# Product-key experts: each token's scatter matmul on its own half of the PE array's rows, with 32 columns

## Chip, core and metric

One NeuronCore of one Trainium2 chip runs the whole program. The metric is the device time of one launch in microseconds (us), as the median of several runs. All inputs and outputs lie in device memory; nothing is computed on the host.

## What is computed

A block of two layers on 4096 tokens of 256 features: cross attention, product-key experts, cross attention with rotary embedding and mask, routed experts. The change touches the product-key experts alone:

```
xn   = rmsnorm(layernorm(x)) * norm_w
q    = xn @ w_q.T                                    # 8 heads, two halves of 128
s1,i1 = top_k(q[...,0,:] . keys[:, :, 0], 8)         # of 64 keys per head
s2,i2 = top_k(q[...,1,:] . keys[:, :, 1], 8)
fs,pk = top_k(s1[:,None] + s2[None,:], 8)            # 8 of the 64 pairs per head
fi    = (i1*64 + i2)[pk]                             # 64 experts of 4096 per token
out   = sum over (head, k) of gelu(xn . expert_down[fi]) * relu(fs) * expert_up[fi]
```

## The kernel before

The experts aren't gathered. For a pair of tiles (128 + 128 tokens; 16 pairs, PAIRS) the kernel works out gelu(xn . expert_down) for all 4096 experts, multiplies it by a weight per (expert, token) that is zero where the token didn't choose the expert, and multiplies the product by all of expert_up. Expert e sits at row e // 32 and column e % 32 (NF = 32), so the 4096 experts are 128 partitions by 32 columns.

The weights come from a scatter by matmul. The 64 selections (8 heads by 8) of a token stand in 64 partitions. `selections` (L850) transposes the selections of a pair of tiles, so that partitions 0 to 63 hold those of the tokens of the first tile and partitions 64 to 127 those of the second, and token t of either tile is one position on the free axis. `expand` (L1060, VectorE, called DVE in the profile) builds for 16 positions (TG) at a time `rows` (one-hot of 128 for the expert's row; L1075) and `cols` (one-hot for the column times the weight, in two float16 parts, a high and a low one; L1073 and L1080). The columns of the second tile are moved up by 32 (L1055), so `cols` is 64 wide: a selection of the first tile has its one in columns 0 to 31, one of the second in 32 to 63. One matmul of `weights` (L834) with `rows` of a position (128 partitions by 128) as the stationary operand and `cols` (128 by 64) as the moving one gives the weights of both tokens at once. A second one adds the low part: 2 matmuls for each of 128 positions, 256 in a pair of tiles, 4096 in all.

`ps_w` has two PSUM banks. A group g of 8 positions (TB) fills one bank, two groups make a step k of 16 positions, and the banks alternate. `weigh` (L1084) multiplies a group's bank into `hid` (L1091), in place.

The order of the work is written out by hand, the same on each engine. On TensorE (PE), `step(m)` (L859) does for each of 8 values of k: `weights` of pair m (32 matmuls), then two groups of `hidden` (L819, 24 matmuls of 256 columns) and a quarter of `similarities` (L803, 3 matmuls of 512 columns) of pair m + 1. Then come `turn` (L790, 8 transposes) of pair m + 2 and `outputs` (L844, 128 float32 matmul instructions of 256 columns) of pair m. Into the last fifth of `outputs` the 4 transposes of `selections` of pair m + 1 are put (L846). The last pair has no `hidden` or `similarities` beside it: its loop (L895) has `weights` alone.

On DVE, `step(m)` (L1114) does `norm` of pair m + 2, `expand(m, 0)`, and for each k `expand(m, k + 1)` and `weigh(m, k)`; at k = 6 `finish` of pair m - 1 (L1101 on). Then it does `winners(m + 1)` (L991), which finds the selections of the next pair with MAX8 and FIND_INDEX8 and ends with L1055, and `split`. ScalarE (ACT) copies `hidden` out of PSUM through gelu (L927) and copies the transposed selections (L934). Three semaphores tie PE and DVE: `one_hot` (a step expanded), `w_ready` (a group's weights are in PSUM) and `weighted` (a group is multiplied in, so its bank is free). A group waits for the one two before it:

```
if not (isinstance(n, int) and n < 2):
    pe.wait_ge(weighted, n - 1)
```

Pairs 2 to 13 run in a hardware loop of two pairs a turn (L891 on PE, L1159 on DVE, L960 on ACT).

Of the kernel before, what the change touches and what calls it, by code (L numbers as in the profile page):

```python
# [13 lines left out]
F16 = mybir.dt.float16  # L14
I32 = mybir.dt.int32
U32 = mybir.dt.uint32
ALU = mybir.AluOpType
# [3 lines left out]
P = 128  # L21
D = 256
# [11 lines left out]
PH, NKEYS, TOPK = 8, 64, 8  # L34
# [572 lines left out]
KH = PH * TOPK  # L607
NF = 32
PARTS = 2
SEL = 2 + PARTS  # L610
PAIRS = TILES // 2
WS = 2.0 ** 15
YS, DS = 2.0 ** 11, 2.0 ** 14
TG = 16
TB = 8
# [23 lines left out]
def product_key_experts(nc, x_in, x_out, mv, pk, up_d, ident_d, identh_d, iota8_d, iota_d, also=()):  # L639
# [12 lines left out]
    with ExitStack() as ctx:  # L652
        def sb(name, shape, dt=F32):
            return ctx.enter_context(nc.sbuf_tensor("pe_" + name, shape, dt))

        def sem(name):
            return ctx.enter_context(nc.semaphore("pe_" + name))

        def ps(name, shape, dt=F32):
            return ctx.enter_context(nc.psum_tensor("pe_" + name, shape, dt))  # L660

        NS = 2 * PH
        T2 = 2 * P
        NB = P // TB
        NG = P // TG
        BPG = NB // NG
# [8 lines left out]
        hid, nw, wq, kT, raw = pk.hid, pk.nw, pk.wq, pk.kT, pk.raw  # L675
# [12 lines left out]
        HS = 2 * PH  # L688
# [4 lines left out]
        ab, abf = sb("ab", [P, 2, HS, TOPK], U32), sb("abf", [P, 2, HS, TOPK], BF16)  # L693
        hit = sb("hit", [P, 2, HS, TOPK, TOPK], BF16)
        ij = sb("ij", [P, 2, HS, TOPK])
        far, col = sb("far", [P, HS, TOPK]), sb("col", [P, HS, TOPK])
        w = sb("w", [P, HS, TOPK])
        w_max, w_inv = sb("w_max", [P, 2]), sb("w_inv", [P, 2])
        w_unit = sb("w_unit", [P, 2, 2])
# [2 lines left out]

        iota = sb("iota", [P, P // 2, 2], F16)
        rows = sb("rows", [P, 2, TG, P], F16)
        eq = sb("eq", [P, TG, 2 * NF], F16)
        cols = sb("cols", [P, 2, PARTS, TG, 2 * NF], F16)
        xr, xo = sb("xr", [P, 2, D]), sb("xo", [P, 2, D])
        st, ag = sb("st", [P, 2, 6]), sb("ag", [P, 2, 2])
        ps_h, ps_w, ps_o = ps("ps_h", [P, 2, 2, T2]), ps("ps_w", [P, 2, 2 * NF, TB]), ps("ps_o", [P, 2, D])
        ps_s, ps_t = ps("ps_s", [P, 2, BANK]), ps("ps_t", [P, DC, T2])  # L710
        ps_sel = ps_t[:].rearrange("p c t -> p (c t)").bitcast(F16)[:, 0:SEL * P].rearrange("p (k t) -> p k t", k=SEL)

# [8 lines left out]
        chain, sel_ready, selT_ready, selT_copied = (sem(n) for n in ("chain", "sel_ready", "selT_ready", "selT_copied"))  # L721
        h_ready, hid_ready, one_hot, eq_ready, w_ready, weighted = (sem(n) for n in (
            "h_ready", "hid_ready", "one_hot", "eq_ready", "w_ready", "weighted"))
        out_ready, summed, stats = sem("out_ready"), sem("summed"), sem("stats")
        scale_dve, scale_act = row_scale(nc, ctx, mv, scale, True, "pe_ln")
        STEPS = 14
        block = ctx.enter_context(nc.Block())

        def pair_of(ap, m):
# [40 lines left out]
        def _(pe):  # L770
            pe.wait_ge(pk.keys_loaded, 48)
            for c in range(DC):
                if c:
                    pe.wait_ge(fold_copied, c)
                for s in range(NS):
                    last = pe.matmul(ps_s[:, s // PH, (s % PH) * NKEYS:(s % PH + 1) * NKEYS],
                                     wq[:, s, c * P:(c + 1) * P], kT[:, s, :], start=True, stop=True)
# [42 lines left out]
                                             start=(c == 0 and n == 0), stop=(c == DC - 1 and n == 2))  # L820
                last.then_inc(h_ready, 1)

            def weights(m, g):

                n = m * NB + g
                if g % BPG == 0:
                    pe.wait_ge(one_hot, m * NG + g // BPG + 1)
                if not (isinstance(n, int) and n < 2):
                    pe.wait_ge(weighted, n - 1)
                buf = (g // BPG) % 2  # L830
                for t in range(TB):
                    at = (g % BPG) * TB + t
                    for k in range(PARTS):
                        last = pe.matmul(ps_w[:, g % 2, :, t], rows[:, buf, at, :], cols[:, buf, k, at, :],  # L834
                                         start=(k == 0), stop=(k == PARTS - 1))
                last.then_inc(w_ready, 1)

            def outputs(m, p, between=None):
# [20 lines left out]
            def step(m, p, turns=True):  # L859

                for k in range(NG):
                    for b in range(BPG):
                        weights(m, k * BPG + b)
                    for g in range(k * HG // NG, (k + 1) * HG // NG):
                        hidden(m + 1, 1 - p, g)
                    similarities(m + 1, 1 - p, k * 2 // NG, k % 4)
                if turns:
                    turn(m + 2)
                outputs(m, p, between=lambda: selections(m + 1))
# [4 lines left out]
            for k in range(2):  # L874
                last = pe.transpose(ps_o[0:1, 0, k * P:(k + 1) * P], peaks[:, k:k + 1], ident[:])
# [16 lines left out]
                for p in range(2):  # L892
                    step(mm * 2 + p, p)
            step(PAIRS - 2, 0, turns=False)
            for g in range(NB):  # L895
                weights(PAIRS - 1, g)
            outputs(PAIRS - 1, 1)

        @block.scalar
        def _(act):  # L900
# [14 lines left out]
            def similarities(m, q):  # L915
                i = m * 2 + q
                act.wait_ge(s_ready, i + 1)
                if not (isinstance(m, int) and m == 0):
                    act.wait_ge(chain, (m - 1) * STEPS + 3)
                act.activation(sim[:, q].rearrange("p s k -> p (s k)"), ps_s[:].rearrange("p g n -> p (g n)"),  # L920
# [45 lines left out]
        def _(dve):  # L966
# [24 lines left out]
            def winners(m, p):  # L991

                n = [0]

                def settle(ins):
                    n[0] += 1
                    ins.then_inc(chain, 1)
                    dve.wait_ge(chain, m * STEPS + n[0])
                    dve.nop(nofuse=True)

                for q in range(2):
                    dve.wait_ge(sim_ready, m * 2 + q + 1)
                    dve.nop(nofuse=True)
                    for s in range(NS):
                        last = dve.max(top[:, q * NS + s, :], sim[:, q, s, :])
                    settle(last)
                    for s in range(NS):
                        last = dve.max_index(topi[:, q * NS + s, :], top[:, q * NS + s, :], sim[:, q, s, :])
# [3 lines left out]
                for h in range(HS):  # L1012
                    last = dve.max(best[:, h, :], grid[:, h].rearrange("p a b -> p (a b)"))
                settle(last)
                for h in range(HS):
                    last = dve.max_index(bi[:, h, :], best[:, h, :], grid[:, h].rearrange("p a b -> p (a b)"))
# [14 lines left out]
                def kind(k):  # L1031
                    return sel[:, k].rearrange("p q (h k) -> p (q h) k", h=PH)
# [17 lines left out]
                settle(dve.tensor_scalar(far[:], ij[:, 1], float(NF), None, ALU.is_ge))  # L1050

                dve.scalar_tensor_tensor(kind(0), ij[:, 0], 2.0, far[:], ALU.mult, ALU.add)
                settle(dve.scalar_tensor_tensor(col[:], far[:], -float(NF), ij[:, 1], ALU.mult, ALU.add))
                for q in range(2):
                    last = dve.tensor_scalar(kind(1)[:, q * PH:(q + 1) * PH], col[:, q * PH:(q + 1) * PH],  # L1055
                                             float(NF * q), None, ALU.add)
                last.then_inc(sel_ready, 1)
                assert n[0] == STEPS, n[0]

            def expand(m, k):  # L1060

                if k == 0:
                    dve.wait_ge(selT_copied, m + 1)
                buf = k % 2
                if not (isinstance(m, int) and m == 0 and k < 2):
                    dve.wait_ge(w_ready, m * NB + (k - 1) * BPG)
                    dve.wait_ge(one_hot, m * NG + k)
                elif k == 1:
                    dve.wait_ge(one_hot, 1)
                at = slice(k * TG, (k + 1) * TG)  # L1070
                narrow, wide = [P, TG, NF, 2], [P, TG, P // 2, 2]
                halves = eq[:].rearrange("p t (a b) -> p t a b", b=2)
                dve.tensor_tensor(halves, selT[:, 1, at].unsqueeze(2).broadcast_to(narrow),  # L1073
                                  iota[:, 0:NF].unsqueeze(1).broadcast_to(narrow), ALU.is_equal).then_inc(eq_ready, 1)
                dve.tensor_tensor(rows[:, buf].rearrange("p t (a b) -> p t a b", b=2),  # L1075
                                  selT[:, 0, at].unsqueeze(2).broadcast_to(wide),
                                  iota[:].unsqueeze(1).broadcast_to(wide), ALU.is_equal)
                dve.wait_ge(eq_ready, m * NG + k + 1)
                for part in range(PARTS):
                    last = dve.tensor_tensor(cols[:, buf, part].rearrange("p t (a b) -> p t a b", b=2), halves,  # L1080
                                             selT[:, 2 + part, at].unsqueeze(2).broadcast_to(narrow), ALU.mult)
                last.then_inc(one_hot, 1)

            def weigh(m, p, k):  # L1084

                if k == 0:
                    dve.wait_ge(hid_ready, m * HG + HG)
                for g in range(k * BPG, (k + 1) * BPG):
                    dve.wait_ge(w_ready, m * NB + g + 1)
                    v = hid[:, p].rearrange("p f (q t) -> p q f t", q=2)[:, :, :, g * TB:(g + 1) * TB]  # L1090
                    dve.tensor_tensor(v, v, ps_w[:, g % 2].rearrange("p (q f) t -> p q f t", q=2),  # L1091
                                      ALU.mult).then_inc(weighted, 1)

            def finish(m, p):

# [54 lines left out]
            for c in range(DC):  # L1150
                dve.wait_ge(hi_ready, c + 2)
                last = dve.scalar_tensor_tensor(down_lo[:, c].rearrange("p f r -> p (f r)"), raw[:, c], to_fit[:, c:c + 1],  # L1152
                                                down_hi[:, c].rearrange("p f r -> p (f r)"), ALU.mult, ALU.subtract)
# [442 lines left out]
```

## Time and profile before

| | us |
|---|---|
| median of 3 runs | 1967.64 (1963.47 to 1967.98) |
| the profiled execution's own time | 1959.81 |
| span of the profile, first to last instruction | 1957.9 |
| PE busy | 1794.0 (92%) |
| DVE busy | 1518.8 (78%) |
| ACT busy | 528.2 (27%) |
| mean granted TensorE clock | 0.950 |

The span is that of one execution, which took 1.9 us more than its span. The weights matmuls (L834) run from 374.7 to 1451 us of it. Engines work beside each other, so busy times don't add up; only what an engine does while another waits for it reaches the end. A PE matmul's duration in the profile is longer than its distance to the next one, since matmuls overlap in the array: for a sum, the distance between starts counts.

### The profile page before, as it was taken

To read this page: it belongs to the slowest core of one execution; us is meant where nothing else is said; L and a number is where in the kernel's file an instruction comes from. 1 tells how busy PE (TensorE), PEld (TensorE's weight loads), DVE (VectorE), ACT (ScalarE), POOL (GpSimd) and SP (SyncE) were. 2 spreads that over 40 slices of the span, in tenths; PEclk is the share of its full clock that TensorE was granted. 3 is DMA by queue.
4 is the path that set the end of the run, shared out by engine and by line. 5 is a ranking of instruction groups with operands and counts; after the bars stand their busy time and mean duration, and the time that the engine had idled before them with its cause. 6 is when DMAs were issued, how large, how long until landed. Compare 5 with 4: busy or idle time off the path is not lost. (4 is left out here: it accounts for less than half of the span.)

```text
span 1957.9 us, 39779 instructions
## 1 busy us (share of the span) xinstructions
PE 1794.0 (92%) x13836; PEld 1545.8 (79%) x13836; DVE 1518.8 (78%) x5071; ACT 528.2 (27%) x916; POOL 137.7 (7%) x182
## 2 busy tenths in 40 slices
PE   4999995899999999999999999999976999998676
PEld 2888884788888888888888888888864888887544
DVE  5777766888988888898898888889865788885433
ACT  1444443323112212212211221221201444443121
POOL 2000000000000000000000000000003111110524
PEclk7999996899999999999999999999998999997588
DMA  8111115900000000000000000000002122220131
GB/s 277 47 53 51 48 41 133 70 5 18 1 17 18 2 17 17 14 6 18 18 1 18 18 2 18 17 12 1 12 12 71 46 86 81 75 66 22 71 107 54
DMA packets 66542, 81.37 MB, mean 42 GB/s; under 512 B 16059, under 2 KB 57989, under 8 KB 65878
## 3 DMA queue, kind: packets, MB, share of 16 engines
q1 hardware_dynamic: 54518, 58.27, 11.8%
q0 software_dynamic: 7712, 16.88, 2.9%
q10 hardware_dynamic: 4160, 4.19, 0.7%
q8 instruction: 96, 1.57, 0.3%
q14 instruction: 56, 0.46, 0.1%
HBM read 59.05 MB, written 25.30 MB: 43 GB/s over the span
## 5 line engine op out<-in xcount | busy, mean ns | idle before, releaser
L844 PE MATMUL pe_ps_o<-pe_up,pb_hid 128*128 128x256 f32 x2048 | 448.1, 379 | 1.9 <-DVE pb_hid L1091 1.9
L844 PEld LDWEIGHTS pe_ps_o<-pe_up,pb_hid 128*128 128x128 f32 x2048 | 386.8, 190 | 53.6 <-DVE pb_hid L1091 2.1
L927 ACT ACTIVATE pb_hid<-pe_ps_h,pe_back 128x512 f32<-128x512 f32 x256 | 175.8, 687 | 507.8 <-PE pe_ps_h L819 507.8
L819 PE MATMUL pe_ps_h<-pe_x_hi,pe_down_hi 128*128 128x256 f16 x1024 | 284.2, 278 | 4.6 <-issue 3.6
L834 PEld LDWEIGHTS pe_ps_w<-pe_cols,pe_rows 128*128 128x128 f16 x4096 | 241.9, 124 | 55.1 <-issue 15.2
L819 PE MATMUL pe_ps_h<-pe_x_lo,pe_down_hi 128*128 128x256 f16 x1024 | 280.7, 274 | 0.0
L819 PE MATMUL pe_ps_h<-pe_x_hi,pe_down_lo 128*128 128x256 f16 x1024 | 280.7, 274 | 0.0
L834 PE MATMUL pe_ps_w<-pe_cols,pe_rows 128*128 128x64 f16 x4096 | 253.4, 248 | 25.5 <-DVE pe_cols L1080 13.1
L1091 DVE TENSOR_TENSOR pb_hid<-pb_hid,pe_ps_w 128x512 f32<-128x512 f32 x256 | 172.4, 685 | 73.8 <-PE pe_ps_w L834 73.5
L362 PEld LDWEIGHTS a_ps_v<-a_vals_bd,a_pT 128*128 128x128 f32 x1280 | 184.8, 190 | 30.7 <-issue 2.1
L362 PE MATMUL a_ps_v<-a_vals_bd,a_pT 128*128 (+1 forms) x1280 | 190.1, 279 | 0.2
L547 DVE TENSOR_REDUCE a_mx<-a_ps_s 128x4 f32<-128x308 f32 x256 | 121.5, 475 | 74.7 <-PE a_ps_s L338 73.3
L338 PE MATMUL a_ps_s<-a_keys_bd,a_qT 128*128 (+1 forms) x512 | 176.4, 427 | 1.9 <-DVE a_pr L549 1.5
L1080 DVE TENSOR_TENSOR pe_cols<-pe_eq,pe_selT 128x1024 f16<-128x1024 f16 x256 | 164.5, 683 | 0.0
L1075 DVE TENSOR_TENSOR pe_rows<-pe_selT,pe_iota 128x2048 f16<-128x2048 f16 x128 | 155.8, 1217 | 0.0
L438 ACT ACTIVATE a_pr<-a_pr 128x616 f32<-128x616 f32 x128 | 91.8, 717 | 232.4 <-DVE a_pr L549 232.4
L549 DVE TENSOR_TENSOR a_pr<-a_ps_s,a_mx 128x308 f32<-128x308 f32 x256 | 122.4, 478 | 8.8
L819 PEld LDWEIGHTS pe_ps_h<-pe_x_lo,pe_down_hi 128*128 128x128 f16 x1024 | 104.1, 102 | 14.6 <-issue 3.8
L819 PEld LDWEIGHTS pe_ps_h<-pe_x_hi,pe_down_hi 128*128 128x128 f16 x1024 | 104.1, 102 | 12.3 <-DVE pe_down_lo L1152 0.8
L819 PEld LDWEIGHTS pe_ps_h<-pe_x_hi,pe_down_lo 128*128 128x128 f16 x1024 | 100.8, 98 | 12.3
L433 ACT ACTIVATE a_pT<-a_ps_t 128x384 f32<-128x384 f32 (+1 forms) x256 | 102.5, 427 | 15.4 <-PE a_ps_t L348 15.2
L934 ACT ACTIVATE pe_selT<-pe_ps_t 128x1024 f16<-128x1024 f16 x16 | 16.4, 1024 | 326.6 <-PE pe_ps_t L856 326.6
(210 smaller groups left out, 2367.8 us busy)
## 6 DMA issues: line engine op xcount, KB each, us to landing
slots_d<-in_blank SPq DMA_DIRECT2D x1, 4160.0 KB, 66.2
re_taken<-slots_d SPq DMA_DIRECT2D x8, 520.0 KB, 7.3
a_x_all<-in_x ACTq DMA_DIRECT2D x4, 1024.0 KB, 14.5
a_xr<-in_x SPq DMA_DIRECT2D x32, 128.0 KB, 2.1
a_xa<-in_x POOLq DMA_DIRECT2D x32, 128.0 KB, 2.3
pb_hid<-in_down SPq DMA_DIRECT2D x1, 4096.0 KB, 18.9
x<-a_xo SPq DMA_DIRECT2D x32, 128.0 KB, 1.7
pe_x<-x SPq DMA_DIRECT2D x16, 256.0 KB, 3.0
```

The source lines that it names most:

```text
L338: pe.matmul(bank, qT[:, p, k // 2, :], keys_bd[:, k // 2, j // TPB, (k % 2) * GRP:(k % 2 + 1) * GRP, :], start=(mask is None), stop=True). ...
L362: last = pe.matmul(ps_v[:, u * VW:(u + 1) * VW], pT[:, k % 2, c - GROUPS[k % 2], :], vals_bd[:, i // TPB, u * UC + c, :], start=(c == 0), ...
L433: act.activation(pT[:, k % 2, 0:n], ps_t[:, k % 2, 0:n], ACT.Copy).then_inc(pT_copied, 1)
L547: dve.tensor_reduce(mx[:, p, k], s, AX.X, ALU.max).then_inc(max_ready, 1)
L549: dve.tensor_tensor(to, s, mx[:, p, k].unsqueeze(2).broadcast_to([P, GRP, SK]), ALU.subtract).then_inc(sub_ready, 1)
L819: last = pe.matmul(ps_h[:, g % 2, j, :], w_part[:, c, f, :], x_part[:, p, c, :], start=(c == 0 and n == 0), stop=(c == DC - 1 and n == 2))
L834: last = pe.matmul(ps_w[:, g % 2, :, t], rows[:, buf, at, :], cols[:, buf, k, at, :], start=(k == 0), stop=(k == PARTS - 1))
L844: last = pe.matmul(ps_o[:, q, :], hid[:, p, f, q * P:(q + 1) * P], up[:, f, :], start=(f == 0), stop=(f == NF - 1))
L927: act.activation(hid[:, p, 2 * g:2 * g + 2, :], ps_h[:, g % 2], ACT.Gelu, scale=back[:, 0:1]).then_inc(hid_ready, 1)
L1075: dve.tensor_tensor(rows[:, buf].rearrange("p t (a b) -> p t a b", b=2), selT[:, 0, at].unsqueeze(2).broadcast_to(wide), iota[:].unsqueeze ...
L1080: last = dve.tensor_tensor(cols[:, buf, part].rearrange("p t (a b) -> p t a b", b=2), halves, selT[:, 2 + part, at].unsqueeze(2).broadcast ...
L1091: dve.tensor_tensor(v, v, ps_w[:, g % 2].rearrange("p (q f) t -> p q f t", q=2), ALU.mult).then_inc(weighted, 1)
```

## The change

Each matmul of `weights` becomes two, one on partitions 0 to 63 (token of the first tile) and one on partitions 64 to 127 (token of the second tile), with 32 columns each. The first writes to bank 0 of `ps_w`, the second to bank 1. So the 64-wide `cols` and `eq` become 32 wide, and nothing has to be moved up by 32. A step k of 16 positions is one unit: its 64 matmuls fill both banks, and they wait until both banks of the step before are multiplied in. `weigh` still has two instructions of 128 x 512 elements, now one for each tile, and both wait for the whole step. `PARTS` is 2, `KH` 64, `TG` 16.

```diff
-            def weights(m, g):
-                n = m * NB + g
-                if g % BPG == 0:
-                    pe.wait_ge(one_hot, m * NG + g // BPG + 1)
-                if not (isinstance(n, int) and n < 2):
-                    pe.wait_ge(weighted, n - 1)
-                buf = (g // BPG) % 2
-                for t in range(TB):
-                    at = (g % BPG) * TB + t
-                    for k in range(PARTS):
-                        last = pe.matmul(ps_w[:, g % 2, :, t], rows[:, buf, at, :], cols[:, buf, k, at, :],
-                                         start=(k == 0), stop=(k == PARTS - 1))
+            def weights(m, k):
+                pe.wait_ge(one_hot, m * NG + k + 1)
+                if not (isinstance(m, int) and m == 0 and k == 0):
+                    pe.wait_ge(weighted, m * NB + 2 * k)
+                for t in range(TG):
+                    for part in range(PARTS):
+                        for q in range(2):
+                            half = slice(q * KH, (q + 1) * KH)
+                            last = pe.matmul(ps_w[:, q, :, t], rows[half, k % 2, t, :], cols[half, k % 2, part, t, :],
+                                             start=(part == 0), stop=(part == PARTS - 1))
                 last.then_inc(w_ready, 1)
...
-        eq = sb("eq", [P, TG, 2 * NF], F16)
-        cols = sb("cols", [P, 2, PARTS, TG, 2 * NF], F16)
+        eq = sb("eq", [P, TG, NF], F16)
+        cols = sb("cols", [P, 2, PARTS, TG, NF], F16)
...
-                settle(dve.scalar_tensor_tensor(col[:], far[:], -float(NF), ij[:, 1], ALU.mult, ALU.add))
-                for q in range(2):
-                    last = dve.tensor_scalar(kind(1)[:, q * PH:(q + 1) * PH], col[:, q * PH:(q + 1) * PH],
-                                             float(NF * q), None, ALU.add)
-                last.then_inc(sel_ready, 1)
+                dve.scalar_tensor_tensor(kind(1), far[:], -float(NF), ij[:, 1], ALU.mult, ALU.add).then_inc(sel_ready, 1)
...
-                    dve.wait_ge(w_ready, m * NB + (k - 1) * BPG)
+                    dve.wait_ge(w_ready, m * NG + k - 1)
...
-                for g in range(k * BPG, (k + 1) * BPG):
-                    dve.wait_ge(w_ready, m * NB + g + 1)
-                    v = hid[:, p].rearrange("p f (q t) -> p q f t", q=2)[:, :, :, g * TB:(g + 1) * TB]
-                    dve.tensor_tensor(v, v, ps_w[:, g % 2].rearrange("p (q f) t -> p q f t", q=2),
-                                      ALU.mult).then_inc(weighted, 1)
+                dve.wait_ge(w_ready, m * NG + k + 1)
+                for q in range(2):
+                    v = hid[:, p, :, q * P + k * TG:q * P + (k + 1) * TG]
+                    dve.tensor_tensor(v, v, ps_w[:, q], ALU.mult).then_inc(weighted, 1)
```

`eq` (L1073) and both instructions of `cols` (L1080) write 128 x 512 instead of 128 x 1024 elements; `rows` stays as it is.

## Rows read from the trace of the kernel before

**Rows 1.** The page, busy time by engine, and the slices of the span

```profile
PE 1794.0 (92%) x13836; PEld 1545.8 (79%) x13836; DVE 1518.8 (78%) x5071; ACT 528.2 (27%) x916; POOL 137.7 (7%) x182
...
PEclk7999996899999999999999999999998999997588
```

**Rows 2.** Busy times and granted clock of four stretches (columns in the first line)

```profile
core 0: us, PE busy (x) PEld busy (x) DVE busy (x) ACT busy (x) POOL busy (x), PEclk, DMA share, GB/s
...
374.00:1429.00 1055.00, 1040.66 (x9186) 908.80 (x9187) 927.69 (x3376) 226.68 (x313) 0.00 (x0) 1.00 0.06 13
1429.00:1455.00 26.00, 15.20 (x198) 13.93 (x196) 24.00 (x40) 0.00 (x0) 0.00 (x0) 0.87 0.07 21
...
1798.00:1842.00 44.00, 40.99 (x198) 40.40 (x197) 22.68 (x95) 11.36 (x20) 15.91 (x16) 0.50 0.14 49
...
309.00:330.00 21.00, 7.05 (x32) 6.21 (x31) 8.33 (x26) 6.66 (x8) 0.00 (x0) 0.50 0.28 102
```

**Rows 3.** Waits from 374 to 1464 us: total us, times, longest

```profile
DVE pb_hid L1091 <- PE pe_ps_w L834: 73.5, 170, 3.5
...
PE pe_ps_w L834 <- DVE pe_cols L1080: 13.1, 6, 4.6
```

**Rows 4.** Timeline of part of a pair: start, us, engine, line, count

```profile
899.77 1.53 PE L834 MATMUL pe_ps_w<-pe_cols,pe_rows 128*128 128x64 f16 x24
...
901.57 0.27 PE L819 MATMUL pe_ps_h<-pe_x_lo,pe_down_hi 128*128 128x256 f16 x1
...
901.68 0.27 PE L819 MATMUL pe_ps_h<-pe_x_hi,pe_down_lo 128*128 128x256 f16 x1
...
903.75 0.38 PE L803 MATMUL pe_ps_s<-pe_fold_hi,pe_x_hi 128*128 128x512 f16 x1
...
903.97 0.38 PE L803 MATMUL pe_ps_s<-pe_fold_hi,pe_x_lo 128*128 128x512 f16 x1
...
904.84 20.45 PE L844 MATMUL pe_ps_o<-pe_up,pb_hid 128*128 128x256 f32 x94
```

**Rows 5.** Timeline, bursts of short matmuls elsewhere

```profile
927.77 0.40 PE L856 MATMUL pe_ps_t<-pe_identh,pe_sel 128*128 128x128 f16 x4
...
1839.21 3.42 PE L1302 MATMUL re_ps_h<-rd_wr,re_yT 128*128 128x8 f32 x16
...
326.00 0.58 PE L878 MATMUL pe_ps_o<-pe_most,pe_one_row 1*128 1x2 f32 x2 [2.09 <-DVE pe_most L1137]
```

**Rows 6.** Groups of instructions of the page, and one line's (last row)

```profile
L834 PE MATMUL pe_ps_w<-pe_cols,pe_rows 128*128 128x64 f16 x4096 | 253.4, 248 | 25.5 <-DVE pe_cols L1080 13.1
...
L1080 DVE TENSOR_TENSOR pe_cols<-pe_eq,pe_selT 128x1024 f16<-128x1024 f16 x256 | 164.5, 683 | 0.0
...
L1048 DVE TENSOR_TENSOR pe_hit<-pe_hit x16: 424/424/426, 364.9 to 1413.8; 128x512 bf16<-128x512 bf16 x16
```

**Rows 7.** Timeline, end of the winners and a turn of the loop

```profile
927.03 0.28 DVE L1053 SCALAR_TENSOR_TENSOR pe_col<-pe_far,pe_ij 128x128 f32<-128x128 f32 x1
927.42 0.29 DVE L1055 TENSOR_SCALAR pe_sel<-pe_col 128x64 f16<-128x64 f32 x2
...
930.80 0.74 DVE L987 TENSOR_SCALAR pe_y<-pe_x,mv,pe_scale 128x256 f32<-128x256 f32 x2 [2.49 <-issue]
...
934.62 1.96 PE L834 MATMUL pe_ps_w<-pe_cols,pe_rows 128*128 128x64 f16 x32 [1.64 <-DVE pe_cols L1080]
```

**Rows 8.** Timeline of the last pair

```profile
1432.04 1.27 DVE L1091 TENSOR_TENSOR pb_hid<-pb_hid,pe_ps_w 128x512 f32<-128x512 f32 x2
1432.83 1.80 PEld L834 LDWEIGHTS pe_ps_w<-pe_cols,pe_rows 128*128 128x128 f16 x32 [2.34 <-DVE pe_cols L1080]
1432.86 1.95 PE L834 MATMUL pe_ps_w<-pe_cols,pe_rows 128*128 128x64 f16 x32 [2.19 <-DVE pb_hid L1091]
...
1436.18 1.27 DVE L1091 TENSOR_TENSOR pb_hid<-pb_hid,pe_ps_w 128x512 f32<-128x512 f32 x2
```

More of the change, by code:

```diff
@@ L695, in product_key_experts @@
         ij = sb("ij", [P, 2, HS, TOPK])
-        far, col = sb("far", [P, HS, TOPK]), sb("col", [P, HS, TOPK])
+        far = sb("far", [P, HS, TOPK])
         w = sb("w", [P, HS, TOPK])
@@ L704, in product_key_experts @@
         rows = sb("rows", [P, 2, TG, P], F16)
-        eq = sb("eq", [P, TG, 2 * NF], F16)
-        cols = sb("cols", [P, 2, PARTS, TG, 2 * NF], F16)
+        eq = sb("eq", [P, TG, NF], F16)
+        cols = sb("cols", [P, 2, PARTS, TG, NF], F16)
         xr, xo = sb("xr", [P, 2, D]), sb("xo", [P, 2, D])
         st, ag = sb("st", [P, 2, 6]), sb("ag", [P, 2, 2])
-        ps_h, ps_w, ps_o = ps("ps_h", [P, 2, 2, T2]), ps("ps_w", [P, 2, 2 * NF, TB]), ps("ps_o", [P, 2, D])
+        ps_h, ps_w, ps_o = ps("ps_h", [P, 2, 2, T2]), ps("ps_w", [P, 2, NF, TG]), ps("ps_o", [P, 2, D])
         ps_s, ps_t = ps("ps_s", [P, 2, BANK]), ps("ps_t", [P, DC, T2])
@@ L725, in product_key_experts @@
         scale_dve, scale_act = row_scale(nc, ctx, mv, scale, True, "pe_ln")
-        STEPS = 14
+        STEPS = 13
         block = ctx.enter_context(nc.Block())
@@ L861, in step @@
                 for k in range(NG):
-                    for b in range(BPG):
-                        weights(m, k * BPG + b)
+                    weights(m, k)
                     for g in range(k * HG // NG, (k + 1) * HG // NG):
@@ L894, in _ @@
             step(PAIRS - 2, 0, turns=False)
-            for g in range(NB):
-                weights(PAIRS - 1, g)
+            for k in range(NG):
+                weights(PAIRS - 1, k)
             outputs(PAIRS - 1, 1)
@@ L1070, in expand @@
                 at = slice(k * TG, (k + 1) * TG)
-                narrow, wide = [P, TG, NF, 2], [P, TG, P // 2, 2]
+                narrow, wide = [P, TG, NF // 2, 2], [P, TG, P // 2, 2]
                 halves = eq[:].rearrange("p t (a b) -> p t a b", b=2)
                 dve.tensor_tensor(halves, selT[:, 1, at].unsqueeze(2).broadcast_to(narrow),
-                                  iota[:, 0:NF].unsqueeze(1).broadcast_to(narrow), ALU.is_equal).then_inc(eq_ready, 1)
+                                  iota[:, 0:NF // 2].unsqueeze(1).broadcast_to(narrow), ALU.is_equal).then_inc(eq_ready, 1)
                 dve.tensor_tensor(rows[:, buf].rearrange("p t (a b) -> p t a b", b=2),
```

## Prediction

> **What bounds the kernel now.** I read the busy shares first: PE 92%, DVE 78% over the whole span, and the granted clock at its upper level (2.4 GHz, printed as 9) in nearly every slice [rows 1]. A share over the whole span doesn't tell the bound of the stage, so next I cut out the stage that the change touches. From 374 to 1429 us, which is 15 of the 16 pairs, PE is busy for 1040.7 of 1055 us at clock 1.00, and DVE for 927.7 [rows 2]. DVE waits 73.5 us for the weights matmuls in 170 places, while PE waits 13.1 us for `cols` in 6 places [rows 3]. So PE sets the pace and DVE follows.
>
> The timeline confirms it by a sum of distances between starts. 24 matmuls of L834 take 1.53 us, the last of them 0.248 long, so they stand (1.53 - 0.248) / 23 = 0.0558 us apart [rows 4, 6]; `hidden` stands 0.109 apart, `similarities` 0.215, and `outputs` (20.45 - 0.379) / 93 = 0.216 [rows 4]. A pair is then 256 x 0.0558 = 14.3, 192 x 0.109 = 20.9, 24 x 0.215 = 5.2, 128 x 0.216 = 27.7 and about 1.1 for the transposes: 69.2 us. Fifteen pairs make 1038 of the 1055 us; the rest is waits and a few us at half clock at the beginning. Only the last pair differs: there PE has the weights alone and DVE is busy for 24 of 26 us [rows 2], so DVE is the bound.
>
> **What limits one scatter matmul.** It streams 64 columns, yet it stands as far from the next one as the f16 transposes L856, which stream 128: (0.40 - 0.22) / 3 = 0.06 [rows 5]. The router's L1302 streams only 8 columns, and 16 of them take 3.42 us, 0.20 each, at clock 0.50 [rows 5, 2]. So short matmuls are spaced by the load of their 128-column stationary operand, and not by the moving columns: halving the moving width from 64 to 32 gains nothing. Nor does a stationary operand of fewer rows load faster, as far as rows can tell: L878, of a single row, has its second matmul some 0.22 us after its first at clock 0.50, no less than L1302's 0.20 with 128 rows [rows 5, 2]. The change loads 128 columns twice where it loaded them once: 8192 loads for 4096. Everything hangs on whether a load into rows 0 to 63 and one into rows 64 to 127 go on at the same time.
>
> **The parts and their prices.**
>
> *Twice as many matmuls.* No row shows two halves of the array. The bounds are 0.0558 us for two (loads fully side by side) and 0.1116 for two (one after the other). Side by side adds nothing; in series adds 15 x 256 x 0.0558 = 214 us to the pairs that PE bounds. I take side by side. The two matmuls share no rows of the array, no partitions of SBUF and no PSUM bank, and the spacing is set by a load and not by the issue of instructions: the matmul after a burst's first load starts 0.03 us behind it [rows 8], so a load and a matmul can leave within half a spacing. The Trainium skill (TensorEngine Tiling (Array Packing), Key Properties) says that different tiles can run LdWeights and Matmul in parallel; by it this term would be zero too. No run of the kernel before shows that.
>
> *Going from the whole array to halves and back.* In 15 pairs there are 8 steps with `hidden` behind each, so 15 x 16 = 240 crossings. The trace has none. Nothing may be lost, which is the lower end, and I see no reason for a gain. At worst the array runs empty: a matmul of `hidden` is in it for 0.27 us at a spacing of 0.109 [rows 4], a tail of 0.16, and the first matmul starts 0.03 behind its load [rows 8], together 0.19 us or 240 x 0.19 = 46 us. I take a load's lag and one load spacing, 0.03 + 0.056 = 0.086 us, since the loads for the other shape can perhaps not be hidden behind the last matmul but the tail may still drain behind them: +20.6 us. The same page states that a change of tiling mode, though not of the tile, drains TensorE. By that rule the upper end would hold, some 2007 us; it speaks against this change, and nothing in the trace can test it.
>
> *DVE, beside PE.* `eq` and two `cols` fall from 0.683 to the 0.424 of a two-byte 128 x 512 operation [rows 6]: 3 x 0.26 = 0.77 us an `expand`, 99 us in all 128. In the 15 pairs almost all of it lies beside PE, which would only be waited for longer. The two `weigh` instructions keep their 512 elements each.
>
> *DVE where it is the path.* (a) In the last pair bursts begin every 4.14 us, as `weigh` does (1432.04, 1436.18) [rows 8]: six periods lose 0.77 and the first about 0.5, -5.1 us. (b) At the 5 turns of the loop after the first that show it, DVE comes back from its branch late and PE waits 1.64 us for `cols` [rows 7]; there `expand` 0 is shorter by 0.77. (c) Both `weigh` instructions now follow the last matmul of a step, so `winners` starts one of them later, +0.6. L1055 goes and `sel_ready` comes at the end of L1053: from 927.71 to 927.31, -0.4 [rows 7]. PE waits for `selections` in every pair, so 10 pairs get +0.2, and the 5 turns 0.2 - 0.77. That is +2.0 and -2.8. (d) Before the first weights PE waits for the same chain: -0.77 - 0.4 = -1.1. Sum of (a) to (d): -7.0 us.
>
> *The new wait.* `weights` of step k + 1 needs both `weigh` instructions of step k, where it had one bank in reserve. In 15 pairs 24 matmuls of `hidden` and 3 of `similarities` lie between, 24 x 0.109 + 3 x 0.215 = 3.3 us, and `weigh` takes 1.27 [rows 8] plus some 0.25 for signals: hidden. Were DVE behind by more than 1.7 us this cover would be gone and every us of lateness would reach PE; but DVE now has 0.77 us less for each step. In the last pair the burst (1.8 us and 0.25) runs beside the `expand` after the next, about 2.3: hidden, closely. DMA queues carry nothing of this, and SP, POOL and ACT do what they did.
>
> **The sum.** 0 + 20.6 - 7.0 = +13.6 us. Against the profiled execution (1957.9 of span, 1959.8 in all) that is 1973.4; it ran 7.8 below the median of the runs, 1967.64, so on the median's footing the forecast is 1981 us, +0.7%. With its unknown crossing cost between 0.03 and 0.19 us the case spans 1968 to 2006.
>
> **The rivals.**
>
> 1. *Crossings are free (the other side, faster).* Loads go side by side and the next shape's load is hidden as any load is today. For it: no gap is seen between L834 and L819 now, and matmuls of f32 and f16 follow each other without one [rows 4]. Against: those all use the whole array. Then -7.0 us: 1961. It decides below 0.03 us a crossing, where 240 x 0.03 eats up the 7.
>
> 2. *Loads in series.* The load path serves one load at a time, whatever rows it goes to. For it: the spacing now is exactly a load's, and a single row loads no faster. Against: the operands share nothing. Then +214, the last pair's period is 64 x 0.0558 + 0.25 + 1.27 = 5.1 instead of 4.14 us, +7, (b) to (d) -1.9, crossings +20.6: +240, 2208 us (2187 to 2233 by the crossings).
>
> 3. *Half side by side.* Loads overlap in part, or issue takes 0.04 us for each pair of load and matmul: two in 0.084 instead of 0.056. Then +107 + 20.6 - 7 = +121, 2088 us; anywhere between 2015 and 2150 with the overlap.
>
> 4. *DVE becomes the bound, or the change does nothing.* DVE only gets shorter, so this would need the wait above to bite. I give it no chance of its own.
>
> **Chances.** The forecast 0.42, rival 1 0.32, rival 2 0.16, rival 3 0.10. The likeliest is 1981, its own range 1968 to 2006. About 0.3% (6 us) is what a measurement of this kernel can tell from no change. Rival 1 lies just beyond it, so I count 0.24 of its 0.32 as faster and 0.08 as the same; of the forecast 0.08 falls within and 0.34 above. Faster 0.24, same 0.16, slower 0.34 + 0.26 = 0.60. The range begins under rival 1, at 1955, and reaches to 2110, into rival 3; left out are rival 2 and the upper part of rival 3, together 2 in 10.
>
> **What the profile after would show.** Loads side by side: a burst of 64 matmuls of L834's successor in about 1.8 us, and a stage from first to last weights about as long as now; in series, 3.6 us and PE's share of the stage near 99% with DVE's falling towards 70%. Crossings: a gap or a longer distance of 0.03 to 0.19 us between the last `similarities` and the first scatter matmul, and again before the first `hidden`. The DVE terms: `cols` at 0.42 us, bursts of the last pair every 3.4 us instead of 4.14, `selections` waited for 0.2 us longer. The prediction is wrong if a burst takes clearly more than 2 us, if the crossing costs over 0.2 us, or if the clock, now 1.00 in the stage, falls because half of the array's rows idle in each matmul.

## The result and the profile after

The changed kernel takes 1884.95 us (median of 4 runs, 1882.76 to 1888.77), the kernel before 1965.56 beside it: a ratio of 0.959, 95% interval 0.957 to 0.962. It is 4.1% faster; forecast were 1981 us and, for the faster rival, 1961. The profiled execution took 1888.8 us, its span is 1886.9, 71.0 shorter than before.

The page of the changed kernel, first parts, and two of its groups (columns as in [rows 1] and [rows 6]):

```profile
PE 1719.3 (91%) x17932; PEld 1439.3 (76%) x17932; DVE 1405.2 (74%) x5039; ACT 528.1 (28%) x916; POOL 137.7 (7%) x182
...
PEclk7999996889999999999999999999888999997588
...
L1084 DVE TENSOR_TENSOR pb_hid<-pb_hid,pe_ps_w 128x512 f32<-128x512 f32 x256 | 164.4, 683 | 113.5 <-PE pe_ps_w L832 113.0
...
L832 PE MATMUL pe_ps_w<-pe_cols,pe_rows 64*128 64x32 f16 x8192 | 148.0, 193 | 24.0 <-DVE pb_hid L1084 11.1
```

PE has 4096 matmuls more and is busy 75 us less. The clock is as before but for two stretches: pair 0, where from 380 to 384 us it was 0.50 (0.98 before), and the last pair, where it was 0.63 (0.89 before). The timeline of the changed kernel shows where the time goes: a burst of the scatter matmuls in the first pair with what follows it, two bursts of a later pair, and a burst's first two matmuls alone.

```profile
386.31 1.11 PE L832 MATMUL pe_ps_w<-pe_cols,pe_rows 64*128 64x32 f16 x64
387.35 0.28 PE L819 MATMUL pe_ps_h<-pe_x_hi,pe_down_hi 128*128 128x256 f16 x1
...
543.05 1.11 PE L832 MATMUL pe_ps_w<-pe_cols,pe_rows 64*128 64x32 f16 x64
...
547.15 0.38 PE L803 MATMUL pe_ps_s<-pe_fold_lo,pe_x_hi 128*128 128x512 f16 x1
547.46 1.11 PE L832 MATMUL pe_ps_w<-pe_cols,pe_rows 64*128 64x32 f16 x64
```

```profile
547.46 0.20 PE L832 MATMUL pe_ps_w<-pe_cols,pe_rows 64*128 64x32 f16 x2
```

Two matmuls of the two halves, about 0.19 us long each, are over in 0.20: they start 0.003 to 0.004 us apart. The 64 of a burst take 1.11 - 0.19 = 0.92 us from first start to last, so two stand 0.92 / 31.5 = 0.0292 from the next two. The forecast was 0.0558 for two. Each burst now has two crossings: the first half-row matmul starts 0.31 us behind the last L803 instead of 0.215 (+0.096), and the first `hidden` 0.12 behind the last half-row one (387.35 - 386.31 - 0.92). Without a crossing that last distance would be the 0.03 of the matmul itself, so it is +0.09. A step of k takes 547.46 - 543.05 = 4.41 us (the middle one of all steps 4.413), before 5.054. Over 120 steps that is -76.9 us.

The waits of the changed kernel, 374 to 1395 us, against [rows 3]:

```profile
DVE pb_hid L1084 <- PE pe_ps_w L832: 113.0, 103, 8.3
...
PE pe_ps_w L832 <- DVE pb_hid L1084: 11.1, 7, 2.2
PEld pe_ps_t L854 <- DVE pe_sel L1050: 8.6, 15, 0.8
...
PE pe_ps_w L832 <- issue: 5.2, 1, 5.2
PE pe_ps_h L819 <- issue: 4.9, 1, 4.9
PE pe_ps_w L832 <- DVE pe_cols L1073: 3.9, 5, 0.9
...
PE pe_ps_t L854 <- DVE pe_sel L1050: 2.8, 9, 0.4
```

The first row rises from 73.5 us: DVE has more slack. The second is where the new wait would show. Its 7 cases are those of the last pair, where the kernel before had 12.5 us in 7 cases; it costs none of the other 15 pairs anything. The two issue rows are new, 10.1 us. In the last pair bursts begin 3.36 us apart, as `weigh` does, though each takes 1.89 us at the lower clock:

```profile
1365.05 1.89 PE L832 MATMUL pe_ps_w<-pe_cols,pe_rows 64*128 64x32 f16 x64 [1.47 <-DVE pb_hid L1084]
...
1368.41 1.89 PE L832 MATMUL pe_ps_w<-pe_cols,pe_rows 64*128 64x32 f16 x64 [1.47 <-DVE pb_hid L1084]
```

From its first weights matmul to its last the last pair took 29.9 us before and takes 24.4. Sum: -76.9 (steps) - 5.4 (last pair) + 10.1 (issue gaps) = -72.2, beside the 71.0 of the spans. The rest is small terms of both signs, such as the turns of the loop and the lower clock behind the gaps.

### The profile page after: what moved, and what is told of

Same layout as the page of the kernel before. It is cut to its first block and busy times, and to the rows that moved or that the text cites. A ratio compares the mean times of both kernels' runs of the same rounds, so it can differ in the third digit from the quotient of the medians.

```text
span 1886.9 us, 47701 instructions
## 1 busy us (share of the span) xinstructions
PE 1719.3 (91%) x17932; PEld 1439.3 (76%) x17932; DVE 1405.2 (74%) x5039; ACT 528.1 (28%) x916; POOL 137.7 (7%) x182
## 3 DMA queue, kind: packets, MB, share of 16 engines
q10 hardware_dynamic: 4160, 4.19, 0.7%
## 5 line engine op out<-in xcount | busy, mean ns | idle before, releaser
L819 PE MATMUL pe_ps_h<-pe_x_hi,pe_down_hi 128*128 128x256 f16 x1024 | 282.5, 276 | 4.3 <-issue 3.3
L819 PE MATMUL pe_ps_h<-pe_x_hi,pe_down_lo 128*128 128x256 f16 x1024 | 281.1, 274 | 4.9 <-issue 4.9
L819 PE MATMUL pe_ps_h<-pe_x_lo,pe_down_hi 128*128 128x256 f16 x1024 | 281.2, 275 | 0.0
L1084 DVE TENSOR_TENSOR pb_hid<-pb_hid,pe_ps_w 128x512 f32<-128x512 f32 x256 | 164.4, 683 | 113.5 <-PE pe_ps_w L832 113.0
L832 PEld LDWEIGHTS pe_ps_w<-pe_cols,pe_rows 64*128 64x128 f16 x8192 | 132.7, 97 | 74.9 <-issue 74.5
L832 PE MATMUL pe_ps_w<-pe_cols,pe_rows 64*128 64x32 f16 x8192 | 148.0, 193 | 24.0 <-DVE pb_hid L1084 11.1
L819 PEld LDWEIGHTS pe_ps_h<-pe_x_hi,pe_down_hi 128*128 128x128 f16 x1024 | 100.6, 98 | 18.5 <-ACT pb_hid L924 1.2
L819 PEld LDWEIGHTS pe_ps_h<-pe_x_hi,pe_down_lo 128*128 128x128 f16 x1024 | 100.9, 99 | 17.7 <-issue 5.3
L819 PEld LDWEIGHTS pe_ps_h<-pe_x_lo,pe_down_hi 128*128 128x128 f16 x1024 | 101.0, 99 | 14.3 <-issue 3.5
L931 ACT ACTIVATE pe_selT<-pe_ps_t 128x1024 f16<-128x1024 f16 x16 | 16.4, 1024 | 328.5 <-PE pe_ps_t L854 328.5
L348 PE MATMUL a_ps_t<-a_ident,a_pr 128*128 128x128 f32 x640 | 101.2, 273 | 0.0
```

The source lines that it names most:

```text
L348: last = pe.transpose(ps_t[:, k % 2, c - GROUPS[k % 2], :], pr[:, p, k // 2, c * P:(c + 1) * P], ident[:])
L819: last = pe.matmul(ps_h[:, g % 2, j, :], w_part[:, c, f, :], x_part[:, p, c, :], start=(c == 0 and n == 0), stop=(c == DC - 1 and n == 2))
L832: last = pe.matmul(ps_w[:, q, :, t], rows[half, k % 2, t, :], cols[half, k % 2, part, t, :], start=(part == 0), stop=(part == PARTS - 1))
L1084: dve.tensor_tensor(v, v, ps_w[:, q], ALU.mult).then_inc(weighted, 1)
```

## The experiments

All are compared with the kernel before on their own chip (1963 to 1964 us). Why two matmuls need 0.029 us came first. Three kernels asked whether rows, loads or moving columns set the distance.

**e1: neighbours on the same half.**

```diff
-                for t in range(TG):
-                    for part in range(PARTS):
-                        for q in range(2):
+                for q in range(2):
+                    for t in range(TG):
+                        for part in range(PARTS):
```

> The changed kernel with its 64 matmuls of a step in another order: the 32 of the first half of the rows, then the 32 of the second, so neighbours share the same half. Theory R (a load's time goes by the rows it fills, so 64 rows take half of 128, and the two halves load side by side): each matmul stands about 0.029 us from the next, a burst takes 1.85 us instead of 0.94, and the time rises by 120 x 0.9 = some 110 us to about 1995. Rival S (loads are served one after the other whatever the half, each in a quarter of the old time): 0.0146 us apart, burst and time unchanged, about 1885. Rival C (a load always takes the 0.056 us that its 128 columns took, and the halves hide it): 0.056 apart, burst 3.6 us, about 2205.

Measured: 1992.1 us, ratio 1.014 (1.012 to 1.016). A burst in its timeline:

```profile
562.91 1.94 PE L832 MATMUL pe_ps_w<-pe_cols,pe_rows 64*128 64x32 f16 x64
```

(1.94 - 0.19) / 63 = 0.028 a matmul (0.029 within each half; around the change of halves some stand closer), and 64 of them one after the other. Rivals S and C are out: in the changed kernel the two halves do hide each other, and this is worth 107 us. Theory R stands after this run, but so does any theory in which one matmul of this form takes 0.029. The edit also puts neighbours into the same PSUM bank, so a change of bank could be what lets two start together. The bursts of e3 and e10 below speak against it: their 17th matmul goes to the other bank on the same rows, and it starts 0.029 and 0.025 us behind the 16th, like any other, and never sooner. No run alternates banks at every matmul on the same rows.

**e2: 16 moving columns, half rows.** Each matmul of the changed kernel gets `few = slice(part * 16, part * 16 + 16)` as its columns, in `cols` and in `ps_w`, so half of each part's weights is left out.

> The changed kernel with 16 instead of 32 moving columns in each matmul (the high part writes columns 0 to 15, the low part 16 to 31; so half of each part's weights is left out). Theory R (loads set the distance): two matmuls still take 0.029 us, burst 0.94, time within 0.5% of the changed kernel. Rival M (moving columns set it: 64 gave 0.056 and 32 give 0.029): two matmuls in 0.015 to 0.02, burst 0.6 us or less, time lower by 120 x 0.35 = some 40 us.

Measured: 1870.4 us in one run. Timeline:

```profile
538.30 0.97 PE L833 MATMUL pe_ps_w<-pe_cols,pe_rows 64*128 64x16 f16 x64
```

Two matmuls went from 0.0292 to (0.97 - 0.17) / 31.5 = 0.0254. Neither theory had that: fewer columns help, but not by half. This suggests some floor near 0.025.

**e3: all 128 rows, 32 moving columns, in the kernel before.** Each half of the columns lacks one of the two parts.

```diff
-                        last = pe.matmul(ps_w[:, g % 2, :, t], rows[:, buf, at, :], cols[:, buf, k, at, :],
-                                         start=(k == 0), stop=(k == PARTS - 1))
+                        few = slice(k * NF, (k + 1) * NF)
+                        last = pe.matmul(ps_w[:, g % 2, few, t], rows[:, buf, at, :], cols[:, buf, k, at, few],
+                                         start=True, stop=True)
```

> The kernel before, all 128 rows in each matmul, with 32 instead of 64 moving columns (the high part writes columns 0 to 31 and the low part 32 to 63; each half of the columns lacks the other part). Theory R: the distance stays 0.056 us, burst 1.8 us, time as before, about 1965. Rival M: the distance falls to 0.029, burst 0.95 us, time lower by 120 x 0.85 = some 100 us.

Measured: 1885.7 us in one run, as fast as the changed kernel without any half rows:

```profile
532.08 1.10 PE L835 MATMUL pe_ps_w<-pe_cols,pe_rows 128*128 128x32 f16 x32
```

(1.10 - 0.19) / 31 = 0.029 us for a matmul that loads 128 rows by 128 columns. That ends theory R, and with it the step of the prediction on which all hung: a load doesn't take 0.056 us, and the distance follows the moving columns. 32 columns more cost 0.0266 us, 0.83 ns each; at 2.4 GHz that is two cycles a column. But `hidden` streams 256 columns in 0.109 [rows 4], one cycle each. What differs is where they are written: L834 writes every eighth element of its bank (`ps_w[:, g % 2, :, t]`; L832 of the changed kernel every sixteenth), L819 and L856 write neighbours.

**e5: the kernel before, columns written side by side.**

```diff
-ps("ps_w", [P, 2, 2 * NF, TB])
+ps("ps_w", [P, 2, TB, 2 * NF])
...
-pe.matmul(ps_w[:, g % 2, :, t], rows[:, buf, at, :], cols[:, buf, k, at, :],
+pe.matmul(ps_w[:, g % 2, t, :], rows[:, buf, at, :], cols[:, buf, k, at, :],
...
-ps_w[:, g % 2].rearrange("p (q f) t -> p q f t", q=2)
+ps_w[:, g % 2].rearrange("p t (q f) -> p q f t", q=2)
```

> The kernel before with nothing changed but the order of ps_w in its PSUM bank: a matmul writes its 64 columns to 64 neighbouring elements instead of every eighth, and the weigh instruction reads them across. The runs so far have 64 columns at 0.056 us and 32 columns at 0.029, with 128 rows too, while the transposes L856 (128 columns, written side by side) also take 0.056. Theory W (a column written apart from its neighbour costs two array cycles, one written beside it costs one): 64 columns fall to about 0.029 us, burst 0.95 instead of 1.76, time lower by 120 x 0.85 = 100 us less what VectorE then holds back: 1865 to 1905. Rival M (matmuls this short cost two cycles a column or the load, whatever they write): 0.056 and 1965 as before. If VectorE reads PSUM slower across, weigh shows it (0.685 us now).

Measured: 1888.1 us, ratio 0.962 (0.960 to 0.964). A burst, and the waits and busy times of its stage:

```profile
532.40 1.10 PE L834 MATMUL pe_ps_w<-pe_cols,pe_rows 128*128 128x64 f16 x32
```

```profile
PE pe_ps_t L856 <- DVE pe_sel L1055: 17.3, 13, 2.0
```

```profile
374.00:1352.00 978.00, 942.71 (x9196) 807.67 (x9195) 913.09 (x3376) 226.59 (x313) 0.00 (x0) 0.99 0.06 14
```

The same 64 columns, the same 128 rows, the same operands: 0.056 us becomes 0.029. Theory W holds and rival M is out. Reading the bank in the other order costs `weigh` nothing (0.681 us a piece against 0.685). Of the 102 us that PE saves (120 x 32 x 0.0266), 75 arrive: DVE is busy 913 of 978 us and PE now waits 17.3 us for the selections, where it was 1.6. Another 4.1 us is an issue gap, of which more below.

**e9: every second element.** `ps_w` as `[P, 2, TB // 2, 2 * NF, 2]`, written at `[:, g % 2, t // 2, :, t % 2]`, and `weigh` in two instructions.

> The kernel before with a matmul's 64 columns written to every second element (8 bytes apart) instead of every eighth; weigh is split in two instructions a group for that, which adds some VectorE time. Theory W as it stands (only a neighbouring element is cheap): 0.056 us as with every eighth. Alternative W2 (the cost grows with the distance, or comes from a span above some width): less than 0.056, down to 0.029 if pairs are as cheap as neighbours. The distance between matmuls decides, not the time.

Measured: 1960.2 us in one run, and the burst is that of before, with its 0.0558:

```profile
540.47 1.95 PE L834 MATMUL pe_ps_w<-pe_cols,pe_rows 128*128 128x64 f16 x32
```

A distance of two elements costs as much as one of eight. Only neighbours were cheap; why the others cost two cycles a column, no run tells.

**e10: the floor.** e5 with the columns of e3 (32, side by side, all rows).

> All 128 rows and 32 neighbouring columns (high and low part to different halves of the columns, so each half lacks the other part). 32 columns at one cycle each would take 0.016 us. The half-row runs with 16 columns or 32 neighbouring ones both stood at 0.0256 for two matmuls. Theory F (a load into the same rows can follow another only after some 0.025 us, so that halves hide one of two): 0.025 to 0.029 for one matmul here, and the burst 0.8 to 0.9. Rival (the 0.0256 is the issue of four instructions): 0.013 to 0.016 for one matmul, burst 0.5 us.

Measured: 1884.6 us in one run.

```profile
530.66 0.95 PE L835 MATMUL pe_ps_w<-pe_cols,pe_rows 128*128 128x32 f16 x32
```

Its matmuls stand (0.95 - 0.17) / 31 = 0.025 us apart instead of the 0.016 of their columns. The rival is out: with halves two loads and two matmuls go in 0.025, but on the same rows one load and one matmul took as long. The Trainium skill (TensorE: Matmul & The Clock Gate, Wait — 56ns, not 53.3ns?) states a floor of about 25 ns from start to start for small matmuls, and for matmuls on the same rows the trace agrees. With halves it doesn't bound single matmuls, since the second starts 0.003 to 0.004 us behind the first. The Trainium skill (TensorE: Matmul & The Clock Gate, Part 3: Packing small matmuls) has about 4 ns between the starts of matmuls on different tiles, and here the trace agrees too.

**e6: both, half rows and neighbours.** The edit of e5 made in the changed kernel.

> The changed kernel with the same reordering of ps_w alone (32 neighbouring elements a matmul). Theory W: two matmuls need only 0.016 us of columns and fall to what sets the 0.0256 of the 16-column run, burst 0.82 instead of 0.94, time lower by some 14 us, about 1871. Rival M: 0.029 for two and the time of the changed kernel, 1885.

Measured: 1870.0 us, ratio 0.952 (0.950 to 0.954), 15 us under the changed kernel, as theory W had it.

```profile
538.94 0.97 PE L832 MATMUL pe_ps_w<-pe_cols,pe_rows 64*128 64x32 f16 x64
```

**e4: the matmul part alone.** VectorE's three instructions of 128 x 1024 and L1053 and L1055 as before; `cols[half, k % 2, part, t, q * NF:(q + 1) * NF]` is each matmul's share.

> The matmul part of the change alone: VectorE still builds eq and cols 64 wide and moves the second tile's columns up by 32, with the three instructions of before; each half-row matmul reads its own 32 columns of the 64. If the gain is TensorE's, burst and distances are those of the changed kernel, and what is missing is the last pair (some 5 us) and up to 1 us at each of 5 turns of the loop: 1890 to 1900. The rival that VectorE's shorter instructions carry the gain has it back near 1960. DVE now works beside a PE pair of 64 us and needs about 61, so it may also begin to bound in places: then 1900 to 1920.

Measured: 1901.3 us (1893.9 to 1905.2), ratio 0.969 (0.967 to 0.971). About three quarters of the gain are TensorE's. The rest, 0.0095 of 1964 or 19 us between medians, is VectorE's, where the forecast had 7; with the intervals of the two ratios it may be some 13 to 25. The profiled executions put it at 14, leaving out pair 0. In e4's the pairs 1 to 14 took 8.0 us more than in the changed kernel's, most of it at five turns of the loop (about 66.0 us a pair against 64.6), and the last pair 5.9 more (30.3 against 24.4). Their spans differ by 5.1 alone, as e4's pair 0 was 5.8 us shorter, with smaller issue gaps, and its first weights came 1.9 sooner. DVE has little slack left beside a PE pair of 64 us: it waits 23.0 us for the weights, where the changed kernel's waits 113.0.

```profile
DVE pb_hid L1088 <- PE pe_ps_w L832: 23.0, 23, 6.4
```

**e8: twice the crossings.**

```diff
-                    weights(m, k)
-                    for g in range(k * HG // NG, (k + 1) * HG // NG):
-                        hidden(m + 1, 1 - p, g)
+                    weights(m, k, (0,))
+                    hidden(m + 1, 1 - p, 2 * k)
+                    weights(m, k, (1,))
+                    hidden(m + 1, 1 - p, 2 * k + 1)
```

> The changed kernel with each burst of 64 matmuls cut in two, a group of hidden behind each half: 240 more crossings between whole array and halves and back over 15 pairs are 120 more round trips, nothing else changes. The trace of the changed kernel has the first half-row matmul 0.312 us behind the last whole one (0.215 its spacing) and the first whole one 0.122 behind the last half-row one, against some 0.03: about 0.19 us a round trip. Theory (each crossing costs its gap): 120 x 0.19 = +23 us, about 1908. Rival (the gap is the start of a burst and hidden elsewhere, or the sum is free): 1885.

Measured: 1929.7 us, ratio 0.983 (0.980 to 0.985), so +45 and not +23. The timeline has each added round trip as expected (two groups of `hidden` around a half burst):

```profile
474.86 0.27 PE L819 MATMUL pe_ps_h<-pe_x_hi,pe_down_lo 128*128 128x256 f16 x1
475.07 0.64 PE L833 MATMUL pe_ps_w<-pe_cols,pe_rows 64*128 64x32 f16 x32
475.64 0.28 PE L819 MATMUL pe_ps_h<-pe_x_hi,pe_down_hi 128*128 128x256 f16 x1
```

0.205 in (0.109 is its spacing) and 0.12 out: 0.19, 23 us in all. Most of the other 22 has its own row:

```profile
PE pe_ps_t L856 <- DVE pe_sel L1053: 22.4, 15, 1.7
```

A step's last half burst now ends one group of `hidden` (1.3 us) later, so `winners` starts later and PE waits for the selections in each pair, 22.4 us against 2.8.

These rows also tell what a crossing waits for. Behind a matmul of 512 columns the first one of the other shape starts 0.096 us later than it would without a crossing, behind one of 256 columns 0.096, and behind one of 32 scattered columns 0.094; in each case it starts 0.067 us before the recorded (modelled) end of the matmul ahead (by the rounded rows of e8, 474.86 + 0.27 - 475.07 = 0.06). Without a crossing the overlap is 0.16 to 0.19. So the next matmul waits until the one ahead has come equally near its end, whatever its length.

**e7 and e11: the issue gaps.** The changed kernel's PE has two gaps in pair 0 that the kernel before lacks; the 4160 KB fill of slots_d is under way, from 327 to 393.6 us. The page counts 128 packets of instructions instead of 96. One such gap, and one of e5:

```profile
381.60 0.39 PE L819 MATMUL pe_ps_h<-pe_x_hi,pe_down_lo 128*128 128x256 f16 x1 [4.86 <-issue]
...
393.92 0.91 PE L834 MATMUL pe_ps_w<-pe_cols,pe_rows 128*128 128x64 f16 x14 [4.05 <-issue]
```

More instructions aren't needed for a gap: e5 has the instructions of the kernel before, in 96 packets, and only goes through them faster. The gaps of pair 0 are longer where PE passes more matmuls in a us of a step: none over 0.6 us at 11.7 (before), 3.5 to 4.1 us in sum at 14 (e3, e5, e10), 5.3 at 17.4 (e1), and 6.3 to 10.2 at 20 to 21 (e2, e4, e6, e8 and the changed kernel with its 10.1).

e7 moves the fill behind the second pair:

> The changed kernel with the 4160 KB fill of slots_d issued after the second pair is stored, not at the beginning (two turns of the SP loop are written out ahead of it). The profile of the changed kernel has two gaps of 5.2 us on PE in the first pair, put down to issue, while that fill keeps the DMA engines at 0.91. If PE waits there for its instructions behind the fill, both go and the time falls by some 10 us, to 1875. Rival (the gaps have to do with the place in the program, not with the fill): they stay, 1885.

Measured: 1910.2 us, ratio 0.973 (0.972 to 0.975), slower than the changed kernel. No gap of PE over 4 us is put down to issue any more, but DVE waits for an x that stands behind the fill:

```profile
DVE pe_y L988 <- DMA pe_x<-x: 34.0, 1, 34.0
```

e11 cuts the fill in 16 parts:

```diff
+            def fill(m):
+                for dst, src, done in also:
+                    n = dst.shape[0] // PAIRS
+                    sp.dma_start(dst[bass.ds(m * n, n)], src[0:n]).then_inc(done, 16)
...
                 residual(m + 1)
+                fill(m)
...
-            pool.wait_ge(rd.filled, 16)
+            pool.wait_ge(rd.filled, 16 * PAIRS)
```

> The changed kernel with the fill of slots_d cut into 16 parts of 260 KB, one behind each pair's store. The whole fill after pair 1 took PE's two 5.2 us gaps away but made the load of x wait 34 us. A part takes about 4 us. If that is the whole story the gaps go and nothing waits: 1875, -10 us on the changed kernel. Rival: each part delays an x or residual load that something waits for: 1885 or above.

Measured: 1874.9 us, ratio 0.955 (0.953 to 0.957): -10, as expected. Both gaps went in e7 and in e11, where the fill was moved or cut. In the changed kernel, e1, e2, e3, e5, e6, e8 and e10 the last gap ends 1.3 to 2.7 us behind the landing of the fill; in e4, whose last gap is of 0.8 us, it ends before it. So the fill is the cause as far as these runs show. That it holds up PE's instructions is the likely way; the profile has no row that ties an instruction's packet to a gap.

**e12: neighbours and parts.** e6 and e11 together.

> The changed kernel with both: neighbouring columns in ps_w and the fill in 16 parts. If the two gains are independent (14 and 10 us): 1860. If the fill in parts gives nothing: 1870.

Measured: 1857.9 us (1856.6 to 1858.7), ratio 0.946 (0.945 to 0.948). It beats both kernels, the changed one by 27 us.

## Why the prediction was wrong

The step that failed stands under "what limits one scatter matmul": "short matmuls are spaced by the load of their 128-column stationary operand, and not by the moving columns: halving the moving width from 64 to 32 gains nothing". e3 and e5 show the opposite. The three rows that carried it could not: L856 stands 0.056 apart because it streams 128 neighbouring columns at one cycle, and L834 because it streamed 64 scattered ones at two. The two numbers were equal by chance. (That L856's distance comes from its columns is inferred from `hidden` and e5; no run changed L856.) L1302 and L878 are float32 at the half clock, and what sets their distance was never tested.

- *PE sets the pace, DVE follows*: right. The sum of 69.2 us a pair is what the trace of before has in its middle pairs.
- *Twice as many matmuls*: the two halves run side by side, as chosen (e1: undoing it costs 107 us). But the price was 0.0558 for two and is 0.0292. This term was put at 0 and is 120 x 32 x (0.0292 - 0.0558) = -102 us: more than the whole miss of 94 us (+13.6 forecast, -80.6 measured). The lower bound given for it, 0.0558, was wrong too, so no range built on it could hold the result.
- *Crossings*: taken at 0.086 us, measured 0.096 in and 0.09 out, +22.7 us where +20.6 stood. The size came near by luck. Most of it was a load spacing of 0.056 us, which e3 and e10 refute, and the tail was taken to drain beside it. The traces show that the tail is waited for: the crossing costs 0.09 to 0.1 us behind each shape of this kernel, and always ends 0.067 us before the recorded end of the matmul ahead. The upper bound of 0.19 was too high, as it took the tail up to that end and added a load's lag. The Trainium skill (TensorEngine Tiling (Array Packing), Key Properties) says that a change of tiling mode drains TensorE. The trace agrees with it, at 0.19 us a round trip and not at the upper end of 2 x 0.19.
- *DVE where it is the path*: the last pair's period was to fall to 3.37 and is 3.36; `cols` takes 0.417 (0.424 forecast); the wait for `selections` rose by 0.13 us a pair (0.2 forecast). At the turns of the loop PE waits up to 0.9 us instead of 1.6 to 1.8. These hold, but "almost all of it lies beside PE" held only for a PE as slow as before. With the faster one DVE's saving is worth more than the 7 us forecast: 14 us between the profiles, 19 between medians (e4).
- *The new wait*: hidden in 15 pairs, as forecast.
- *DMA queues carry nothing of this*: missed. PE, passing more instructions in a us, met the fill and stood still for 10.1 us.
- *The clock*: 0.99 in the stage, so half rows didn't lower it there. In the last pair, where PE idles between shorter bursts, it was 0.63 where it had been 0.89; DVE sets the pace there.
- *Rival 1* had the sign and the wrong reason: crossings aren't free. Rivals 2 and 3 are out by the timeline.

With the right price the prediction's own sum gives -102 + 22.7 - 7.0 = -86, and -76 with the issue gaps; measured was -80.6 between medians and -71.0 between the spans.

## What to carry to other kernels

Before pricing a short matmul, look at the pattern of its output: here columns written apart cost twice those written side by side, and a three-line change of the PSUM layout gave as much (0.962) as the rewrite under study (0.959), though together they gave more. When two different shapes show the same distance, change one size of one of them before calling it a common limit. When a bound engine gets faster, price the slack of the next one anew, and look whose instructions or loads share the DMA engines with a large transfer.

## What the runs showed of the hardware

At clock 1.00: a float16 matmul with 128 stationary columns stood 0.0558 us from the next for 64 columns written every second or every eighth element, 0.029 for 64 neighbours and for 32 scattered ones, 0.025 for 32 neighbours. On alternating halves of the rows two of them took 0.0292 (32 scattered) and 0.025 (32 neighbours, or 16 scattered), on the same half 0.029 each for 32 scattered ones. VectorE read the bank in the other order at the same 0.68 us for 512 elements a partition. Going from full rows to halves and back cost 0.19 us with 32 scattered columns, and 0.18 with 32 neighbours (e6: 0.312 in, 0.105 out), and each crossing ended 0.067 us before the recorded end of the matmul ahead.
